# A gated cross-attention block on eight cores: group 0 transposed ahead of the Wq-Wk fold, the Wv-Wo fold in concurrent pairs, the first u as one float32 product

### What is the reference?

```
lat = layernorm(layernorm(x), gl, bl)
kv  = concat([layernorm(ctx, gm, bm), lat], axis=1)          # 128 rows for each batch element
q, k, v = lat @ Wq, kv @ Wk, kv @ Wv                         # 16 heads of 64
alphas  = softmax(where(mask, q k^T / 8, -inf))
x = x + tanh(g_xattn) * ((alphas v) @ Wo)
n = layernorm(x)
x = x + tanh(g_ffn) * ((gelu((n @ U1) @ V1 + b1) @ U2) @ V2 + b2)
```

### What was edited?

- The transposes of group 0 read the standardised rows and stand ahead of the Wq-Wk fold, with 18 warming products ahead of them (22 before) and 3 behind the fold (5 and 5 before, around the transposes). ScalarE and VectorE split the latents of group 0 before they evict the fold. The transfer of the columns goes out ahead of Wq.
- VectorE standardises in place in `raw`; GpSimd scales and shifts from `raw` into `kv`.
- The Wv-Wo fold runs as two pairs; the two units of a pair alternate and use different halves of the rows.
- The u of batch element 0 is one float32 product a half, from probabilities that VectorE copies out of PSUM into the buffer of x; ScalarE's high part and VectorE's low part fall away for it. x is loaded after that product.
- ScalarE's eviction of a group's keys is in two steps, latents and context, which can stand apart.
- The lists of all engines are in another order.

The core of the diff (the rest of the lists is the same steps in another order):

```diff
-WARMING = 22
-KEPT_WARM = 5
+WARMING = 18
+KEPT_WARM = 3
...
-        FOLD_B = [bank[n] for n in (4, 5, 7, 7)]
+        FOLD_B = [bank[n] for n in (4, 5, 7, 5)]
...
+            sp.wait_ge(u_done, 2 * FIRST)
+            sp.dma_start(x1[:, :, :], x_in).then_inc(x_in_done, 16)
...
-                    mm = pe.transpose(KVT_BANKS[g][:, b * P:(b + 1) * P], kv[:, g % 2, b, :], ident[:, :])
+                    mm = pe.transpose(KVT_BANKS[g][:, b * P:(b + 1) * P], raw[:, GB * g + b, :], ident[:, :])
...
-                if b == 0 and h == 0:
+                if s == 0 and h == 0:
+                    pe.wait_ge(kv_done, 1)
+                elif h == 0 and (s == FIRST or b == 0):
                     pe.wait_ge(kv_lo_done, s // GB + 1)
                 pe.wait_ge(pT_lo_done, 2 * s + h + 1)
                 if s == 0:
-                    pe.wait_ge(b_lo_done, h + 1)
+                    pe.wait_ge(b_lo_done, 4 if h else 1)
 
                 wait(pe, u_lo_done if s <= NB - GB else u_hi_done, 2 * (s - 1) + h + 1)
                 half = slice(h * W2, (h + 1) * W2)
-                split3(u_bank[h][:, :], kv_hi[:, e, b, :], kv_lo[:, e, b, :], pt_hi[:, half],
-                       pt_lo[:, half]).then_inc(u_done, 1)
+                if s < FIRST:
+                    mm = pe.matmul(u_bank[h][:, :], kv[:, 0, b, :], pt_first[:, half], start=True, stop=True)
+                else:
+                    mm = split3(u_bank[h][:, :], kv_hi[:, e, b, :], kv_lo[:, e, b, :], pt_hi[:, half], pt_lo[:, half])
+                mm.then_inc(u_done, 1)
...
-            def b_fold(n):
-                if n == 0:
+            def b_fold(m):
+
+                if m == 0:
                     pe.wait_ge(wvo_in, 32)
-                    pe.wait_ge(t0_out_act, 3)
-                elif n == 1:
                     pe.wait_ge(t0_out_act, 4)
-                elif n == 2:
+                else:
+                    pe.wait_ge(b_lo_done, 2)
                     pe.wait_ge(t0_out_dve, NC - len(T0_ON_ACT))
-                else:
-                    pe.wait_ge(b_lo_done, n)
                 for j in range(4):
-                    mm = fold(FOLD_B[n], n, j, w_vo[:, 0, :, :], w_vo[:, 1, :, :])
-                mm.then_inc(fold_b, 1)
-
-
-
-            def keep_warm(n):
-                for _ in range(n):
-                    pe.matmul(y_bank[:, :], ones[:, 0:P], ones[:, :], start=True, stop=True)
-
-            pe.wait_ge(ones_done, 1)
-            keep_warm(WARMING)
-
-
-            for m in range(2):
+                    for n in (2 * m, 2 * m + 1):
+                        mm = fold(FOLD_B[n], n, j, w_vo[:, 0, :, :], w_vo[:, 1, :, :])
+                        if j == 3:
+                            mm.then_inc(fold_b, 1)
+
+            def a_fold(m):
                 pe.wait_ge(wqk_in[m], 32)
-
                 for j in range(4):
                     for n in (2 * m, 2 * m + 1):
                         mm = fold(FOLD_A[n], n, j, w_qk[:, 0, :, :], w_qk[:, 1, :, :])
                         if j == 3:
                             mm.then_inc(fold_a, 1)
-            keep_warm(KEPT_WARM)
+
+            def keep_warm(n):
+                for _ in range(n):
+                    pe.matmul(y_bank[:, :], ones[:, 0:P], ones[:, :], start=True, stop=True)
+
+            pe.wait_ge(ones_done, 1)
+            keep_warm(18)
             kv_transposes(0)
-            keep_warm(KEPT_WARM)
+            a_fold(0)
+            a_fold(1)
+            keep_warm(3)
             t_first(0)
             t_first(1)
             t_first(2)
             t_first(3)
             t_first(4)
             t_first(5)
+            scores(0, 0)
             t_first(6)
             t_first(7)
-            scores(0, 0)
+            b_fold(0)
             kv_transposes(1)
             scores(0, 1)
-            b_fold(0)
+            scores(1, 0)
             b_fold(1)
             t_beside(1, 0)
-            scores(1, 0)
+            p_transposes(0, 0)
+            scores(1, 1)
             t_beside(1, 1)
...
-            def kv_transposed(g):
+            def kvT_rows(g):
+                return KVT_BANKS[g][:, :].rearrange("p (b f) -> p b f", b=GB)
+
+            def latents(g):
 
                 e = g % 2
                 wait(act, scores_done, 2 * GB * (g - 1))
                 if g == 0:
                     act.wait_ge(cols_in, 16)
                 act.wait_ge(kvT_done, g + 1)
-                t_rows = KVT_BANKS[g][:, :].rearrange("p (b f) -> p b f", b=GB)
-                act.activation(latT_hi[:, e, :, :], t_rows[:, :, F:KV], ACT.Identity, scale=col[:, GL:GL + 1],
+                act.activation(latT_hi[:, e, :, :], kvT_rows(g)[:, :, F:KV], ACT.Identity, scale=col[:, GL:GL + 1],
                                bias=col[:, BL:BL + 1]).then_inc(latT_hi_done, 1)
-                act.activation(kvT[:, e, :, F:KV], t_rows[:, :, F:KV], ACT.Identity, scale=col[:, GL:GL + 1],
+                act.activation(kvT[:, e, :, F:KV], kvT_rows(g)[:, :, F:KV], ACT.Identity, scale=col[:, GL:GL + 1],
                                bias=col[:, BL:BL + 1]).then_inc(kvT_out, 1)
-                act.activation(kvT[:, e, :, 0:F], t_rows[:, :, 0:F], ACT.Identity, scale=col[:, GM:GM + 1],
+
+            def context(g):
+                act.activation(kvT[:, g % 2, :, 0:F], kvT_rows(g)[:, :, 0:F], ACT.Identity, scale=col[:, GM:GM + 1],
                                bias=col[:, BM:BM + 1]).then_inc(kvT_out, 1)
 
             def a_hi_part(n):
...
+            act.dma_start(col[:, :], cols).then_inc(cols_in, 16)
             for n in range(2):
                 pairs = slice(NC // 2 * n, NC // 2 * (n + 1))
                 act.dma_start(w_qk[:, 0, pairs, :], wqT[n]).then_inc(wqk_in[n], 16)
-            act.dma_start(col[:, :], cols).then_inc(cols_in, 16)
+            load_exp_table()
+            latents(0)
             a_hi_part(0)
             a_hi_part(1)
             a_hi_part(2)
+            gates()
             a_hi_part(3)
-            kv_transposed(0)
-            gates()
+            context(0)
             t_first(0)
             t_first(2)
-            load_exp_table()
             t_first(4)
             t_first(5)
             t_first(6)
-            kv_transposed(1)
             exp_half(0, 0)
...
-                wait(dve, kv_lo_done, g - 1)
                 for b in range(GB):
-                    mm = dve.tensor_scalar(kv[:, e, b, :], raw[:, GB * g + b, :], kv_mv[:, e, b, 0:1],
+                    mm = dve.tensor_scalar(raw[:, GB * g + b, :], raw[:, GB * g + b, :], kv_mv[:, e, b, 0:1],
                                            kv_r[:, e, b:b + 1], ALU.subtract, ALU.mult)
                 mm.then_inc(z_done, 1)
...
+            def pt_half(s, h):
+                wait(dve, u_done, 2 * (s - 1) + h + 1)
+                dve.wait_ge(pT_done, 2 * s + h + 1)
+                dve.tensor_copy(pt_first[:, h * W2:(h + 1) * W2], tr_bank[h][:, :]).then_inc(pT_lo_done, 1)
+
             def pt_lo_half(s, h):
                 half = slice(h * W2, (h + 1) * W2)
-                dve.wait_ge(pT_hi_done, 2 * s + h + 1)
+                dve.wait_ge(pT_hi_done, 2 * (s - FIRST) + h + 1)
...
+            lat_lo(0)
             a_lo_part(0)
             a_lo_part(1)
-            lat_lo(0)
             a_lo_part(2)
             a_lo_part(3)
...
-                pool.wait_ge(kvT_done, g + 1)
-                pool.tensor_tensor(kv[:, g % 2, :, :], kv[:, g % 2, :, :],
+                pool.wait_ge(z_done, g + 1)
+                if g == 2:
+                    pool.wait_ge(u_done, 2 * FIRST)
+                if g >= 2:
+                    pool.wait_ge(kv_lo_done, g - 1)
+                pool.tensor_tensor(kv[:, g % 2, :, :], raw[:, GB * g:GB * (g + 1), :],
                                    row[:, GAMMA:GAMMA + 1, :].to_broadcast([P, GB, D]), ALU.mult).then_inc(kv_scaled, 1)
...
```

### What does the profiler show before the change?

The page is one execution under the profiler, slowest core; times in us unless marked ns, Lnnn a source line. Parts: engine busy times, 40 slices in busy tenths (PEclk is TensorE's granted clock), DMA queues, the critical chain, the costliest instruction groups (busy, mean ns, idle before and its releaser), DMA issues.

```text
span 149.0 us, 3164 instructions; the slowest of 8 cores (147.8 to 149.0 us)
## 1 busy us (share of the span) xinstructions
PE 141.1 (95%) x1082; PEld 126.2 (85%) x1082; DVE 108.1 (73%) x279; ACT 116.5 (78%) x402; POOL 68.3 (46%) x76
## 2 busy tenths in 40 slices
PE   6958999999999999999999999999999999999971
PEld 2444999998998899999999999999999999998641
DVE  1551879897899898579887689887796974365642
ACT  1126349999999999989999899897969679566850
POOL 1200724970565379725473406960693954131100
PEclk9999999999999999999999999999999999999998
DMA  4989910000000000000000000000000000000112
GB/s 119 221 128 383 296 34 2 2 4 0 0 0 0 4 0 0 2 4 2 0 0 4 0 0 2 7 0 0 0 0 4 0 0 2 0 4 0 35 35 70
DMA packets 3295, 5.09 MB, mean 34 GB/s; under 512 B 624, under 2 KB 1776, under 8 KB 3280
## 3 DMA queue, kind: packets, MB, share of 16 engines
q1 hardware_dynamic: 2768, 4.24, 10.1%
q10 hardware_dynamic: 512, 0.66, 1.9%
HBM read 4.38 MB, written 0.52 MB: 33 GB/s over the span
## 4 chain that ended last, share of the span: by engine, by line
PE 87%; DMA 6%; ACT 2%; DVE 2%; ACTq 1%; issue 1%; DVEq 0%
PE bank L371 19%; PE bank L312 15%; PE bank L313 14%; PE bank L314 14%; PE bank L411 10%; DMA w_qk<-wqT 6%; PE bank L449 5%; PE bank L319 3%; PE bank L334 1%; PE bank L492 1%; PE bank L519 1%; ACT w_qk L837 1%; PE bank L505 1%; PE bank L541 1%; DVE a_lo L1154 1%
## 5 line engine op out<-in xcount | busy, mean ns | idle before, releaser
L1413 POOL TENSOR_TENSOR probs<-probs,rsum 128x512 f32<-128x512 f32 x32 | 33.1, 1040 | 41.4 <-DVE rsum L1082 41.4
L780 ACT ACTIVATE probs<-bank,neg_max 128x128 f32<-128x128 f32 x128 | 46.2, 407 | 1.2 <-DVE neg_max L1075 1.1
L371 PE MATMUL bank<-kvT,tT 128*128 128x128 f32 x256 | 34.0, 275 | 0.0
L371 PEld LDWEIGHTS bank<-kvT,tT 128*128 128x128 f32 x256 | 31.9, 191 | 0.9
L780 ACT ACTIVATION_READ_ACCUMULATOR probs<-bank,neg_max 128x1 f32 x128 | 31.3, 247 | 0.0
L1087 DVE TENSOR_TENSOR pt_lo<-bank,pt_hi 128x512 fp32r<-128x512 f32 x32 | 21.4, 682 | 6.7 <-ACT pt_hi L787 6.5
L1075 DVE TENSOR_REDUCE neg_max<-bank 128x4 f32<-128x512 f32 x32 | 21.9, 686 | 0.6
L761 ACT ACTIVATE tT<-bank 128x512 f32<-128x512 f32 x29 | 18.4, 634 | 4.8 <-PE bank L314 4.3
L787 ACT ACTIVATE pt_hi<-bank 128x512 fp32r<-128x512 f32 x32 | 19.6, 630 | 1.5 <-PE bank L411 1.2
L1070 DVE TENSOR_TENSOR bank<-bank,mask_add 128x256 f32<-128x256 f32 x32 | 13.7, 427 | 9.4 <-PE bank L371 9.3
L312 PE MATMUL bank<-latT_hi,a_hi 128*128 128x256 f32 x64 | 19.8, 309 | 0.6 <-DVE latT_lo L1045 0.6
(11 more groups left out here) (101 smaller groups left out, 275.6 us busy)
## 6 DMA issues: line engine op xcount, KB each, us to landing
w_qk<-wkT SPq DMA_DIRECT2D x2, 256.0 KB, 4.3
w_qk<-wqT ACTq DMA_DIRECT2D x2, 256.0 KB, 6.7
w_vo<-wvT SPq DMA_DIRECT2D x1, 512.0 KB, 6.3
w_vo<-wo SPq DMA_DIRECT2D x1, 512.0 KB, 7.4
raw<-kv_in SPq DMA_DIRECT2D x1, 512.0 KB, 8.7
x<-x_in SPq DMA_DIRECT2D x1, 512.0 KB, 9.7
out<-raw SPq DMA_DIRECT2D x3, 128.0 KB, 1.8
raw<-kv_in SPq DMA_DIRECT2D x1, 256.0 KB, 5.2
```

The source lines that it names most:

```text
L371: mm = pe.matmul(sc_bank[h][:, n * P:(n + 1) * P], tT[:, g % 2, k, 2 * c:2 * c + 2, :].rearrange("p h q -> p (h q)"), kvT[:, g % 2, k, :], ...
L780: mm = act.activation(probs[:, e, c, :], sc_bank[h][:, n * P:(n + 1) * P], ACT.Exp, bias=neg_max[:, e, c:c + 1], accum_out=sums[:, e, c:c ...
L1413: pool.tensor_tensor(v, v, rsum[:, s % 2, HB * h:HB * (h + 1)].unsqueeze(2).to_broadcast([P, HB, KV]), ALU.mult).then_inc(probs_done, 1)
```

### What were the times without the change?

| | us |
|---|---|
| median of 3 runs (lowest, highest) | 151.31 (150.49, 152.22) |
| the profiled execution, its own time | 150.83 |
| its span on the slowest core (all cores 147.8 to 149.0) | 149.0 |
| PE busy | 141.1 (95%) |
| PEld busy | 126.2 (85%) |
| ACT busy | 116.5 (78%) |
| DVE busy | 108.1 (73%) |
| POOL busy | 68.3 (46%) |

### What was predicted before the run?

The prediction took TensorE to bound the kernel. Its terms, 2.5 - 0.3 + 1.5 - 0.35, summed to a gain of 3.35 us; allowing for some tenths of waits it expected 148.2 us, range 146.6 to 150.2.

### Faster or slower?

| | before | after |
|---|---|---|
| median us of four executions | 151.22 (150.49 to 152.22) | 146.82 (146.41 to 147.11) |
| the profiled execution, its own time | 150.83 | 146.89 |
| span of the slowest core, us | 149.0 | 145.1 |
| median span of the eight cores, us | 148.25 | 144.35 |

What follows compares the result with a forecast made beforehand.

Steps and rivals of the forecast that it cites:

- The start gains 2.5: Before the first latent product: transposes and split of group 0 ahead of the Wq-Wk fold start it near 12.4, gaining 2.5 us.
- 0.3 for the column transfer sent out first: At the start: the small column transfer, sent ahead of the weights, may delay them a little; 0.3 us taken off.
- The paired fold gains 1.5: Wv-Wo fold: 3.9 us in all before; paired on two halves of the rows it takes twice 1.16, gaining 1.5 us.
- The first u as one float32 product costs 0.35: First u: a float32 product over 512 columns takes 0.89 us, three split products 0.72; twice 0.17 is a 0.35 loss.
- Standardising in place shifts no work of TensorE: Standardising of the rows: done in place it shifts none of TensorE's work; no us counted in the sum.
- The new order may turn some tenths into waits: Lists of three nearly full engines: their new order may turn some tenths of a us into waits.
- A fall of TensorE's clock behind the shorter warming: First eight latent pairs: clock falling from 2.4 to 1.2 GHz doubles their 6.0 us, giving 154 us; slower by over 1%: 0.06.

### Why was the prediction right, and where it was off?

The forecast was 148.2 us, from 3.35 us of gain; measured were 146.8 and 4.4. The direction and the bound were right: TensorE is busy in every window of the middle, and what shortens its list or starts it sooner arrives at the end, as long as nothing else makes it wait. **The main cause of the gain** is the earlier start together with the faster Wv-Wo fold: the first latent product starts 2.1 us sooner on the median core, and with the late start alone put back the kernel took 148.8 instead of 146.8 us; the Wv-Wo fold takes 2.2 instead of 3.8 us, and with its pairing alone taken back the kernel took 147.8.

Term by term:

- *The start gains 2.5, less 0.3 for the column transfer sent out first.* The median core gained 2.1, the core that was slowest 2.9. The weights of the fold were there when TensorE came to them on every core, so nothing shows the 0.3. The 2.5 were read from the slowest core, where TensorE had waited 1.57 for weights of the Wq-Wk fold; on five of the eight cores it had not waited for them. With the transposes moved ahead no core waits for a transfer there, and the cores start 0.5 apart instead of 1.2. The metric did not gain by that: the slowest core stood 0.75 above the median one before and after.
- *The paired fold gains 1.5.* It gained 1.6, but not all by pairing. Two units side by side without pairing take 1.64, not twice 1.09; pairing gives 1.1 in all, and moving the last two units together gives 0.5. The Trainium skill's "TensorE: Matmul & The Clock Gate", Part 3 on packing small matmuls, says that products whose operands lie on distinct groups of rows run concurrently; the trace agrees, with 1.1 for eight float32 products in alternation against 1.64 in sequence. On three cores TensorE now waits 0.3 to 0.75 for the weights of this fold, which the forecast had no term for.
- *The first u as one float32 product costs 0.35.* **This is the step that failed.** TensorE's price was about right, 0.86 against 0.78 a half, 0.2 to 0.3 with the products around it (the three split products were priced at 0.72, where the 48 products in 6.02 us of the row give 0.75 and the loss comes to 0.3). But with the three split products put back the kernel did not get faster by that; it took 149.7 us, 2.9 more. On core 3 the float32 product needs only the shifted rows, which GpSimd has at 27.2, while the split ones need their low part, which it has at 30.4; TensorE is at that place at 28.45. I had read the step as pure cost, since the kernel before had no wait there: its first u started at 33.0 and the low part was ready at 30.7. The early start and the short fold bring TensorE there 4.5 us sooner, GpSimd in its new order has the low part only 0.3 sooner, and what had 2.3 us of room becomes a wait of 1.8, behind which half of the cores run on at half the clock. With an order of GpSimd's steps that makes the low part sooner, the split products might do as well; that was not run.
- *Standardising in place shifts no work of TensorE.* That is so, but the list of GpSimd was reordered with it: with late start, fold and first u all put back in the new order, GpSimd on core 3 had the low part of the rows 2.3 us later than in the kernel before, TensorE waited 1.6 for it, and the kernel took 152.2 us against 150.6.
- *The new order may turn some tenths into waits.* Apart from the wait for the fold's weights on three cores it did the reverse. Start, fold and first u by TensorE's own times give 2.1 + 1.6 - 0.3 = 3.4 on the median core, and it gained 3.9; the stretch between the first latent product and the last y is 0.8 shorter than fold and first u account for, the feed-forward part 0.15 longer, and I can't put the 0.8 down to one step. More weight lies on what the order prevents. With the early start alone in the old kernel the time was 151.0 against 150.6: VectorE stood at the statistics of group 1, waiting for a transfer, with the copy that frees a bank for TensorE behind it. With that copy moved ahead it was 153.5, with TensorE waiting up to 3.3 for the standardised rows. With the Wv-Wo fold and half of the first scores put in front of them as well it was 150.2, even with the kernel before.
- *A fall of TensorE's clock behind the shorter warming, over the first latent products, is the strongest way to a slower kernel.* It did not happen there: the 18 warming products ended between 6.8 and 8.4 us, TensorE then waited at most 1.6 for the rows of group 0, and the granted clock of the latent products was 1.00 on all eight cores. How long the warming products run slowly differs by core, which my 6.9 from one core's row left out. In kernels that made TensorE wait 1.8 to 3.3 later on, the clock did fall on some cores.

So the sum of 3.35 stood 1.05 below the measured 4.4. About half of that is the middle of the kernel, and half the times of the kernel before measured beside the changed one, which were 0.6 above its later 150.6. It came out that near although one of its terms has the wrong sign for what the part does in these lists; that is luck. The parts don't add: taken back one at a time they cost 2.0, 1.0 and 2.9, in sum 5.9, more than the 4.4 that all of it gives; taken back together they cost 5.4 in the new order, which leaves a kernel slower than before.

What stays open: which step of the middle gives the last 0.8, whether the float32 product is needed once GpSimd's steps stand in another order, and which single order beyond the fold's place is enough to bear the early start. The smallest set was not found.

### What carries over to other kernels?

When the bounding engine is to reach a point sooner by x us, look up for each of its next waits how long the awaited thing had been ready; every room smaller than x becomes a wait, unless the awaited thing moves forward too, and these waits name the steps of other engines that must move or fall away with it. A dearer operation that needs one input less can be worth more than it costs exactly then; compare it with moving that input's steps forward on the engine that makes it, if that engine has idle time ahead of them. In a list with fixed order, look for a step that waits for a transfer and stands in front of a copy that frees a bank for the bounding engine.

### What did the runs show of the hardware?

- Behind a TensorE wait of 1.8 to 3.3 us in the middle of dense work the granted clock was halved on some cores. With the first u put back to split products, core 0 waited 1.8 and was granted 0.50 from 32 to 34. With the early start and the moved copy in the old kernel, core 0 waited 3.3 and was granted 0.50 from 24 to 28, and half of a batch element's scores, usually 0.81 to 0.89, took 1.66. It did not follow every wait: in the first of these kernels cores 1 and 7 waited the same 1.8 and were granted 1.00 in the windows behind it, and in the second core 2 waited 2.4 and was granted 1.00. The Trainium skill's "TensorE: Matmul & The Clock Gate", Part 1, names the two levels 1.2 and 2.4 GHz and idleness as what brings the lower one; the trace agrees on the levels, and shows a fall after some waits of this length and none after others.
- Two units of the fold, which use different halves of the rows, took 1.64 in sequence, 1.10 in alternation and 1.09 for one alone: alternating made the second unit free.
- The rows of group 1, 256 KB a core, took 3.9 to 6.7 us from issue to landing on the eight cores of one execution of the changed kernel, and 5.0 to 8.6 in that of another kernel with the same transfers ahead of them.
